# The value product of the attention issued whole in every second step instead of by halves in every step

### Which function is being tuned?

```python
def reference(x, Wq, bq, Wk, bk, Wv, bv, Wo, bo, Aq, Bq, Av, Bv, router_w, router_b, we_gate, we_up, we_down):
    # x: (8, 512, 256) float32, 16 heads of 16, rank 8, 8 experts, 2 for each token
    xn = _layernorm(x, axis=-1)
    # attention; lora(x, W, b, A, Bm) = x @ W.T + b + 4 * (x @ A.T @ Bm.T)
    q, k, v = lora(xn, Wq, bq, Aq, Bq), xn @ Wk.T + bk, lora(xn, Wv, bv, Av, Bv)
    scores = jnp.einsum('bhqd,bhkd->bhqk', q, k) / np.sqrt(D)
    weights = jax.nn.softmax(scores, axis=-1)
    attn = jnp.einsum('bhqk,bhkd->bhqd', weights, v)   # heads merged
    attn = attn @ Wo.T + bo
    # experts: softmax over the two largest router logits, tokens sorted by expert
    moe = sum over the two experts of weight * ((silu(xn @ we_gate[e]) * (xn @ we_up[e])) @ we_down[e])
    return x + attn + moe
```

### What was edited?

A value product of four heads is issued as a whole, 512 columns for each head, in the odd steps (the product of key block t in step 2t + 3, the last one in step 1 of the next unit). The even steps have none. The work in the other steps, the waits and their counts are unchanged.

```diff
-            def attend(w, g, t, half):
+            def attend(w, g, t):
-                if t == 0 and half == 0:
+                if t == 0:
                     pe.wait_ge(vaug_done, w + 1)
                     wait_if(pe, osb_ready, w)
                 pe.wait_ge(exp_done, NS * w + HG * (t + 1))
-                n = T // 2 * half
                 for j in range(HG):
-                    last = pe.matmul(o_ps[32 * j:32 * j + 32, n:n + T // 2], v_aug[:, g, t, j, :],
-                                     probs[:, t % 2, T * j + n:T * j + n + T // 2],
-                                     start=(t == 0 and half == 0), stop=(t == TT - 1 and half == 1), tile_position=(0, 32 * j))
-                if half == 1:
-                    last.then_inc(av_done, 1)
+                    last = pe.matmul(o_ps[32 * j:32 * j + 32, :], v_aug[:, g, t, j, :], probs[:, t % 2, T * j:T * j + T],
+                                     start=(t == 0), stop=(t == TT - 1), tile_position=(0, 32 * j))
+                last.then_inc(av_done, 1)
...
-                        if i >= 2:
-                            attend(u, g, i // 2 - 1, i % 2)
-                        elif kind != "first" or g > 0:
-                            attend(u - 1, (g - 1) % G, TT - 1, i)
+                        if i % 2 and i >= 3:
+                            attend(u, g, i // 2 - 1)
+                        elif i % 2 and (kind != "first" or g > 0):
+                            attend(u - 1, (g - 1) % G, TT - 1)
...
-            for half in range(2):
-                attend(UNITS - 1, G - 1, TT - 1, half)
+            attend(UNITS - 1, G - 1, TT - 1)
```

### What did one profiled run look like?

How to read it: one execution, slowest core, us unless ns; L and a number is a source line. 1 busy time by engine, 2 the same in 40 slices (tenths; PEclk the granted TensorE clock), 3 DMA queues, 4 the chain that set the end, 5 groups by cost and what they waited for, 6 DMA issues and landing times.

```text
span 819.4 us, 17901 instructions
## 1 busy us (share of the span) xinstructions
PE 734.6 (90%) x4946; PEld 416.9 (51%) x4947; DVE 596.2 (73%) x1241; ACT 422.5 (52%) x881; POOL 250.5 (31%) x309
## 2 busy tenths in 40 slices
PE   4757677885799999998799999999999999999997
PEld 3524334433688888887533444444434444444443
DVE  4646577662477777765688989989898998989931
ACT  2223233312233333332246768868677786868874
POOL 1474635540000000000006420816326072450814
PEclk9879989887999999999757999999999999999999
DMA  7277877765433333325406344544545435344220
GB/s 239 90 239 223 277 224 254 230 182 156 150 97 102 102 102 102 103 91 150 148 2 157 86 111 132 121 110 105 141 111 137 110 111 129 104 116 130 80 66 27
DMA packets 74156, 109.54 MB, mean 134 GB/s; under 512 B 12260, under 2 KB 45190, under 8 KB 74118
## 3 DMA queue, kind: packets, MB, share of 16 engines
q1 hardware_dynamic: 56034, 81.26, 34.0%
q0 software_dynamic: 6144, 16.79, 7.9%
q10 hardware_dynamic: 11940, 11.04, 4.4%
HBM read 63.36 MB, written 45.09 MB: 132 GB/s over the span
## 4 chain that ended last, share of the span: by engine, by line
PE 71%; DVE 5%; SPq 3%; issue 3%; ACT 1%; ACTq 1%; DMA 1%; DVEq 0%
PE o_ps L795 18%; PE s_ps L739 16%; PE st_ps L783 15%; PE s_ps L698 7%; PE st_ps L688 3%; PE st_ps L673 2%; PE st_ps L723 2%; PE st_ps L582 1%; SPq L454 1%; DVE nmax L1206 1%; PE st_ps L680 1%; PE st_ps L754 1%; PE st_ps L668 1%; PE o_ps L754 1%; DVE nmax L1075 1%
## 5 line engine op out<-in xcount | busy, mean ns | idle before, releaser
L963 ACT ACTIVATE probs<-st_ps 128x512 f32<-128x512 f32 x512 | 278.0, 596 | 109.4 <-PE st_ps L783 104.5
L1206 DVE TENSOR_REDUCE nmax<-s_ps 128x2 f32<-128x1024 f32 x248 | 302.7, 1225 | 21.3 <-PE s_ps L698 18.8
L795 PE MATMUL o_ps<-probs,v_aug 128*32 128x256 f32 x2048 | 168.2, 401 | 0.2 <-ACT probs L963 0.2
L783 PE MATMUL st_ps<-stack 50*128 50x512 f32 x512 | 145.0, 510 | 4.7 <-issue 3.7
L698 PE MATMUL s_ps<-stack 48*128 48x512 f32 x496 | 113.1, 422 | 1.3 <-DVE nmax L1206 1.2
L1298 POOL COPY v_aug<-v_st 128x256 f32<-128x256 f32 x32 | 12.7, 401 | 321.8 <-DMA v_st<-v_scr 216.0
L783 PEld LDWEIGHTS st_ps<-stack 50*128 50x128 f32 x512 | 58.8, 188 | 95.7 <-ACT probs L963 45.3
L739 PE MATMUL s_ps<-wgu_hi,xgT 128*128 x288 | 106.0, 407 | 1.2 <-DVE xgT L1214 0.6
L922 ACT ACTIVATE work<-s_ps 128x256 f32<-128x256 f32 x72 | 27.6, 383 | 122.3 <-PE s_ps L739 122.3
L795 PEld LDWEIGHTS o_ps<-probs,v_aug 128*32 128x32 f32 x2048 | 40.9, 109 | 95.3 <-ACT probs L963 51.9
L1278 POOL DMA_INDIRECT xg_scr<-work,pos_b x64 | 66.0, 1032 | 38.3 <-issue 18.1
(11 more groups left out here) (147 smaller groups left out, 960.2 us busy)
## 6 DMA issues: line engine op xcount, KB each, us to landing
qk_scr<-stack SPq DMA_DIRECT2D x64, 256.0 KB
stack<-qk_scr SPq DMA_DIRECT2D x128, 128.0 KB, 2.9
work<-xg_scr SPq DMA_DIRECT2D x72, 128.0 KB, 2.1
yg_scr<-work SPq DMA_DIRECT2D x72, 128.0 KB, 1.7
work<-in_x SPq DMA_DIRECT2D x16, 512.0 KB, 4.0
stack<-qk_scr SPq DMA_DIRECT2D x128, 64.0 KB, 3.0
v_scr<-work ACTq DMA_DIRECT2D x8, 512.0 KB, 5.4
v_st<-v_scr SPq DMA_DIRECT2D x8, 512.0 KB
```

What stands on the lines that cost most here:

```text
L783: pe.matmul(st_ps[:, RING_BANK[(g, n)], :], stack[rows, g, 1, T * j + P * t:T * j + P * t + P], stack[rows, g, 0, T * j:T * j + T], start= ...
L795: last = pe.matmul(o_ps[32 * j:32 * j + 32, n:n + T // 2], v_aug[:, g, t, j, :], probs[:, t % 2, T * j + n:T * j + n + T // 2], start=(t = ...
L963: act.activation(probs[:, t % 2, T * j:T * j + T], st_ps[:, RING_BANK[(g, n)], :], ACT.Exp, scale=float(D) ** -0.5).then_inc(exp_done, 1)
L1206: dve.tensor_reduce(nmax[:, g % 2, :, k], s_ps[:, h:h + 2, :], X, ALU.max, negate=True).then_inc(max_done, 1)
```

### How fast was the old version?

| what | value |
|---|---|
| time, median of 3 runs | 826.15 us (823.28 to 828.92) |
| time of the profiled execution | 821.19 us |
| its span | 819.4 us |
| TensorE busy | 734.6 us, 90% |
| VectorE busy | 596.2 us, 73% |
| ScalarE busy | 422.5 us, 52% |
| TensorE, 500 to 600 us | 99.96 us of 100 |
| VectorE, 500 to 600 us | 90.17 us of 100 |
| ScalarE, 500 to 600 us | 75.73 us of 100 |
| granted clock, 460 to 819 us | 1.00 |

### What did the forecast say?

It took a slackless cycle of TensorE and ScalarE through three PSUM banks as the bound: 2.50 + 0.43 = 2.93, taken as 2.8 us, 1.0 us for each of 30 units, about +29 on 826; forecast 854 us, between 836 and 874.

### Faster or slower?

The kernel now needs 4.1% more time.

The changed kernel takes 855.39 us (median of 4 runs, 853.10 to 861.55) against 826.42 us (823.28 to 828.92): 1.041 times as long, 95% interval 1.036 to 1.047. The profiled execution took 853.88 us, its span is 852.1 us against 819.4.

A forecast was written before the change was run, and what follows sets the result against it.

The forecast's parts named there:

- The main cause: Steady attention: TensorE and ScalarE hand three PSUM banks to and fro without slack; the two-step cycle goes from 2.50 to 2.8 us.
- a whole product at 1.0 us: Between odd scores and next even ones: a whole value product takes 1.0 us, at most 1.14, against 0.57 for half.
- The reading of the cycle before: Two steps of attention before the change: 0.07 + 1.25 + 0.62 + 0.56 = 2.50 us, with no slack.
- The sum: Whole attention: 1.0 us for each of 30 units, less in the two last, about +29 us on 826.
- A part of the cycle was to be given back: In the cycle, the waiting score product finds the weights after it already loaded: 2.93 us becomes 2.8.
- the loss was taken alike for all units: Each unit: 0.3 us for three of its four cycles, 0.1 for the fourth with transposes and output copy; 1.0 us.
- The other side: Steady attention: TensorE alone sets the pace, banks absorb unevenness; 18 us less, 808 us; faster by over 1% had chance 0.09.

### Why was the prediction right, and where terms were off?

**The main cause.** The prediction was that TensorE and ScalarE pass three PSUM banks to each other in a cycle without slack, and that a longer stretch of TensorE's program inside it costs most of its length. It cost all of it. The whole value product was put between the score tile that waits for a bank (the odd one of a step) and the score tile that frees the next exponential. From the start of the one to the start of the other it took 1.23 us before and 1.65 us after, and the cycle of two steps went from 2.49 to 2.93 us. A sequence took 53.37 us instead of 49.27, and 28 of the 32 units 372.6 us instead of 344.5. The runs bear it out at two places of the cycle. With the two plain score products moved out of the stretch, and the whole product left in it, the cycle fell to 2.67 us, the 28 units to 352.0 us and the kernel to 835.0 us. With exponentials of half the size the cycle fell by what the exponential lost, to 2.72 us, and the kernel to 827.2 us. That this is also the time before the change (826 to 828) is a coincidence, as the cycle was still 0.23 us longer than before and other parts of a unit were shorter.

**The product is not dear, its place is.** With the two halves of before issued one behind the other in the odd step, the kernel took 855.7 us, the time of the change. The prediction took a whole product at 1.0 us, half of one being 0.57; it measured 0.99 us.

**VectorE was not it.** Its maxima waited longer after the change, 56.5 us in all against 21.3. With maxima of 0.69 us instead of 1.22, 28 units took 372.6 us, as with full ones.

**The reading of the cycle before.** The prediction added it up as 0.07 us to the bank's next score, 1.25 to the next even score, 0.62 to its exponential and 0.56 for the exponential. The 0.56 is how far apart the starts of four exponentials in a row lie on average; one lasts 0.60 us. The first of the four ended at 646.22, and of the two score tiles at 646.25 it is the second, at 646.27, that needs its bank. So the parts are 0.05 + 1.23 + 0.61 + 0.60 = 2.49 us, and the 0.05 is the hand-over, not slack: it is the same 0.05 us after the change, where the tile plainly waits. TensorE was held up by only 0.02 us in this step (1.26 us to the next, 1.24 in the step before it). Its own pace, 2.47 us for two steps, and the cycle were nearly equal before; the change made the one shorter and the other longer.

**The sum.** It was put at 1.0 us for each of 30 units, 29 us in all; measured were 29.0 us between the medians, and 4.10 us for four units. Two terms under it were off, and that they made up for each other was luck. A part of the cycle was to be given back, since the plain scores find their weights loaded while the score ahead waits: 2.93 was cut to 2.8. It stayed at 2.93, since the products still came 0.66 us behind the odd score, as in a stretch without a wait. And the loss was taken alike for all units: three of four units lost 1.19 to 1.35 us, the one with the output projection 0.21. There TensorE twice works 2 us on the projection between two score pairs, and the trace shows one idle wait of its matmuls for an exponential in the unit, of 0.31 us, behind the second of them.

**The other side.** The strongest way to a faster kernel was that TensorE alone sets the pace: 0.14 us saved for each pair of steps, 808 us. The saving is there in the matmuls: 0.57 twice against 0.99. It would have needed slack in the cycle, and there was next to none. TensorE showed 99.96 us busy in 100 before the change, and yet 0.44 us were added to a cycle in which its own work became less. The Trainium skill, Perfetto Trace Analysis, section "Identifying the Most-Contended Engine", says that the busy share of matmuls is no good measure of how close TensorE is to its roofline; the trace agrees in so far as work that showed 99.96% busy could be issued in 0.15 us less for each pair of steps once it was issued whole. The Trainium skill, Perfetto Trace Analysis, section "Optimization Strategy", reads a gap that repeats on the engine that should be saturated as a possible sign of too few buffers. TensorE's wait of 0.30 us ahead of the odd score, once in a cycle after the change, is such a gap. No run had a fourth bank in the ring, so whether one would close it is not shown; the kernel's other tiles take four banks for the plain scores and one for the output.

**What the account lacked.** The expectation behind the runs that sent a score tile ahead took the bank as the only tie. With one score tile sent ahead of the product, the cycle fell to 2.69 us, not to 2.5: the exponential then waited for the product, which still read the buffer of probabilities it was to write. Put into one place of a unit, this gave 0.23 us in each of three units and took 0.62 us in the fourth, where the tile had to wait for VectorE's addition, and the kernel stayed at 857.5 us. In three places it took 887.3 us. In the traced execution of 880.7 us a sequence with the granted clock at 1.00 took 55.5 us against 53.4, and that is the larger part of the loss, 14.7 us of the 27 by which it was longer than the changed kernel's; most of the rest lies in stretches where the granted clock was between 0.57 and 0.91.

### What carries over to other kernels?

Ahead of a change in the order of work, follow one buffer round: from the wait that claims it, over all that stands behind that wait in the same engine's program, to the operation that frees it. If that round takes as long as the engine's own work, as here, what is put into the stretch adds its full length, even if it makes the engine's work less (0.42 us in, 0.44 us on the cycle); what is taken out of it comes back (0.24 us of matmuls out, 0.26 us off the cycle). Where other work gives the buffer time, as the output projection did here, little of it shows (0.21 us in that unit against 1.19 to 1.35 in the others). A second buffer on the same path has to be followed too before one tile is moved, since it may hold the work in place when the first lets go.

### What did the runs show of the hardware that was not expected?

Two halves of a value product, 16 matmul records, took 1.00 us back to back, and 8 records of twice the columns 0.99. Apart from each other the halves took 0.57 each. So a visit costs some 0.14 us above the streaming, whatever the number or length of the products in it. It is paid between the score matmuls (two row groups) and the products (four column groups); that the change of kind is its cause is not shown, as no run had the same visit without one. The Trainium skill, TensorEngine Tiling (Array Packing), section "Key Properties", says that a change of the tiling mode drains TensorE; the 0.14 us would fit that. The Trainium skill, Perfetto Trace Analysis, section "Matmuls", holds larger matmuls more efficient where they are possible; between 256 and 512 columns in one visit the runs here show no more than 0.01 us.

A score matmul that waited for a bank started 0.05 us after the exponential that freed it had ended, before the change and after it alike.

Two stretches differed between executions, both outside the steady part. In the opening of the attention, 400 to 440 us, the mean granted clock was 0.57 before, 0.53 after and 0.87 with the halved maxima, where the third transpose came 6.8 us earlier than after. The clock need not be all of it. From the first to the third transpose of the attention it took 22.5 us with the halved maxima and 27.2 after; 2.1 of the 6.8 us lay ahead of the first, and the maxima themselves were shorter. With one score tile ahead in a single step the clock was 0.62 there and that part took 24.9 us, but the third transpose came 3.8 us later than after. Behind the last transpose the clock fell to its lower level in some executions: for 20 us with the halved maxima, right after TensorE had been busy for 6.3 of 7 us, and that part took 39.1 us instead of 31.8. So differences of a few microseconds between such kernels are better read from one steady stretch than from the whole time.
